# Contraction index of the convolution as column * 8 + row, four A buffers, and the y scratch by block of 8 channels and image

**Profiler page.** The page is one execution under the profiler, slowest core; times in us unless marked ns, Lnnn a source line. Parts: engine busy times, 40 slices in busy tenths (PEclk is TensorE's granted clock), DMA queues, the critical chain, the costliest instruction groups (busy, mean ns, idle before and its releaser), DMA issues.

```text
span 3088.5 us, 50401 instructions
## 1 busy us (share of the span) xinstructions
PE 2849.5 (92%) x17050; PEld 2429.0 (79%) x17050; DVE 1947.8 (63%) x3798; ACT 993.4 (32%) x1901; POOL 346.5 (11%) x303
## 2 busy tenths in 40 slices
PE   8999999999677777879999999999999999999998
PEld 6778877777566666758888888888888888888888
DVE  3466555565566566756667766666667766666674
ACT  5233333333122222233333333333333333343333
POOL 3021011010100000001111111111111111111110
PEclk9999999999888988889999999999999999999997
DMA  3366766767789999751222122122222122111120
GB/s 129 145 158 172 183 189 173 202 186 185 179 224 228 226 228 229 189 190 55 91 85 69 68 92 71 68 68 68 78 95 71 68 77 86 68 68 68 68 69 21
DMA packets 290296, 385.18 MB, mean 125 GB/s; under 512 B 24290, under 2 KB 194018, under 8 KB 284719
## 3 DMA queue, kind: packets, MB, share of 16 engines
q1 hardware_dynamic: 173434, 313.49, 33.8%
q10 hardware_dynamic: 116756, 70.33, 9.8%
HBM read 221.20 MB, written 162.53 MB: 124 GB/s over the span
## 4 chain that ended last, share of the span: by engine, by line
PE 40%; DVE 11%; issue 3%; POOL 1%; ACT 1%; DMA 1%; DVEq 0%; ACTq 0%; POOLq 0%
PE work L1002 20%; PE acc L1002 11%; PE ffn L1002 9%; DVE zh L1239 3%; DVE u L1236 2%; DVE s L1185 2%; DVE r L1181 2%; POOL s L971 1%; DVE zl L1241 1%; ACT u L1123 1%; PE ffn L1027 0%; DMA x<-w_scratch 0%; DVE r L1187 0%; DMA x<-in_fc_wT 0%; DMA x<-in_L_conv_Wo 0%
## 5 line engine op out<-in xcount | busy, mean ns | idle before, releaser
L759 DVE STREAM_TRANSPOSE T<-A 128x672 f32<-128x672 f32 x448 | 346.6, 842 | 188.2 <-DMA A<-rel_kernel 160.0
L1123 ACT ACTIVATE u<-work,bu 128x512 f32<-128x512 f32 (+1 forms) x200 | 136.1, 681 | 842.8 <-PE work L1002 840.4
L1271 DVE TENSOR_TENSOR hl<-hf,hh 128x256 fp32r<-128x256 f32 (+1 forms) x400 | 168.2, 421 | 326.2 <-ACT hh L1143 326.2
L1002 PE MATMUL work<-xth,wu_hi 128*128 128x512 f32 (+1 forms) x800 | 313.8, 392 | 13.1 <-DVE xtl L1168 13.1
L1002 PE MATMUL acc<-wo_hi,zh 128*128 128x512 f32 x784 | 314.0, 401 | 11.6 <-DVE zl L1241 11.6
L599 PE MATMUL psVA<-wv_hi,xthA 128*128 128x512 f32 x784 | 321.0, 409 | 0.0
L599 PE MATMUL psVA<-wv_lo,xthA 128*128 128x512 f32 x784 | 312.9, 399 | 0.0
L1002 PE MATMUL work<-xth,wu_lo 128*128 128x512 f32 (+1 forms) x800 | 312.9, 391 | 0.0
L1002 PE MATMUL work<-xtl,wu_hi 128*128 128x512 f32 (+1 forms) x800 | 312.8, 391 | 0.0
L599 PE MATMUL psVA<-wv_hi,xtlA 128*128 128x512 f32 x784 | 312.4, 398 | 0.0
L1002 PE MATMUL acc<-wo_hi,zl 128*128 128x512 f32 x784 | 310.2, 396 | 0.0
(11 more groups left out here) (133 smaller groups left out, 5700.5 us busy)
## 6 DMA issues: line engine op xcount, KB each, us to landing
y_scratch<-yB SPq DMA_DIRECT2D x128, 392.0 KB, 7.0
y<-y_scratch SPq DMA_DIRECT2D x192, 256.0 KB, 5.1
xA<-in_x SPq DMA_DIRECT2D x98, 256.0 KB, 3.3
xt_scratch<-xtA SPq DMA_DIRECT2D x98, 256.0 KB, 3.4
xt<-xt_scratch SPq DMA_DIRECT2D x24, 1024.0 KB, 7.0
x<-in_x SPq DMA_DIRECT2D x24, 1024.0 KB, 5.0
out<-r SPq DMA_DIRECT2D x24, 1024.0 KB, 5.0
A<-rel_kernel ACTq DMA_DIRECT2D x248, 74.5 KB, 5.7
```

The source lines that it names most:

```text
L759: tr = nc.vector.transpose(turned[:, :, jj], windows)
L1002: mm = nc.tensor.matmul(out, a[p], b[q], start=(first and i == 0), stop=(last and i == 2))
L1123: nc.scalar.activation(u[:, m % 2, 0:n], work[m % 2][:, 0:n], ACT.Silu, bias=bu[:, m:m + 1]).then_inc(u_ready, 1)
L1271: nc.vector.tensor_tensor(hl[:, m % HR, 0:pairs], hf[:, m % 2, 0:pairs], hh[:, m % HR, 0:pairs].bitcast(F32), ALU.subtract).then_inc(hl_re ...
```

**Timings so far.**

- time, median of 3 runs: 3094.24 us (3091.0 to 3100.99)
- profiled execution: 3090.3 us, its span 3088.5 us
- TensorE matmul busy: 2849.5 us (92%)
- VectorE busy: 1947.8 us (63%)
- ScalarE busy: 993.4 us (32%)
- transposes of `convolve` (448): first at 791.1 us, last at 1312.9 us
- stretch 1000 to 1100 us: PE busy 73.16, DVE 58.50, ACT 21.50 us; granted clock 0.88; DMA share 0.92, 227 GB/s
- stretch 1260 to 1300 us: PE busy 36.07, DVE 32.19 us of 40; granted clock 0.87; DMA share 0.60, 150 GB/s
- `groups`, from about 1326 us to the end: waits of 1500 to 3088 us name no DMA; PE busy tenths are 9 throughout
- y<-y_scratch: 192 issues of 256 KB, 5.1 us from issue to landing

**Task.**

```python
u = silu(x @ Wu + bu)                    # x: layer-normed tokens, 12544 x 512
v = silu(x @ Wv + bv)                    # 1024 channels
a = r.reshape(2n-1, 2m-1, heads, hd) * GAMMA ** dist    # a 27 x 27 kernel for each channel, made by a small MLP
y = irfft2(rfft2(v, s=(2n, 2m)) * rfft2(t, s=(2n, 2m)))[:n, :m]   # = sum over (i', j') of a[i-i', j-j'] * v[i', j']
x = x + (u * y) @ Wo + bo
# second half: layer norm, Haar transform, two dense layers with gelu, added to x
```

**Change tried.** Three things change in and around `convolve`.

- The contraction index within a half is now column * 8 + row (the eighth row is padding, 14 x 8 = 112 partitions) where it was row * 16 + column (two columns of padding, 7 x 16 = 112). A 32-partition block so holds 4 columns x 8 rows. The window of A that one partition loads grows from 596 to 745 elements, each transpose reads it with an inner step of 27 elements where it was 1, and v is loaded to every eighth partition.
- A has four buffers. They lie in the place of the first xt tile (and, later, of xt and lln), so the load of xt for the first group moves from `values` to behind the last transpose of `convolve`. The first four A loads are issued late in `values`.
- The y scratch is [128 blocks, 64 images, 8 channels, 196 positions]. A chunk of y is stored by one DMA with 6272 bytes in a row for each partition, where it was two with rows of 784 bytes. In `groups` each load of y is cut at image borders into four DMAs, and SyncE's loop over groups is written out.

```diff
--- before.py
+++ after.py
@@ -52,15 +52,18 @@
 A_ROW = 768
 CC = 16
 CHUNKS = D // CC
+YC = CC // 2
+AR = 4
 VC = P
 V_PIECES = 6
 FIRST_PIECES = (0, 20, 40, 58, IMAGES)
 MORE_PIECES = (0, 22, 43, IMAGES)
 TROWS = ROWS_HALF + SIDE
-PAD = 16
-VP = ROWS_HALF * PAD
+PAD = ROWS_HALF + 1
+VP = SIDE * PAD
 HALF_SIDE = SIDE // 2
-WINDOW = (TROWS + 1) * REL + 2
+COLS = 32 // PAD
+WINDOW = (TROWS + PAD - 2) * REL + SIDE - 2 + COLS
 GT = 4
 GROUPS = -(-TILES // GT)
 LN1_EPS, LN2_EPS, RMS_EPS = 1e-6, 1e-5, 1e-6
@@ -452,11 +455,10 @@
                 src = d["L0_conv_Wu"].rearrange("(k p) n -> p k n", p=P)[:, half * EC // 2:(half + 1) * EC // 2, :]
                 sp.dma_start(wu_stage, src).then_inc(wu_staged, 16)
 
-            def first_xt():
+            def first_A():
                 sp.wait_ge(wu_lo, WU_PARTS)
-                for s in range(2):
-                    sp.wait_ge(xt_stored[s], 16 * (GT // 2))
-                load_xt(sp, env, 0, GT)
+                for i in range(AR):
+                    load_A(sp, env, i, i)
 
 
 
@@ -470,13 +472,11 @@
                 at = before_pair(i)
                 more_pairs(sp, load, done, at)
                 first_v(i)
-                more_pairs(sp, load, at, at + 2)
-                load_A(sp, env, i, i)
-                more_pairs(sp, load, at + 2, at + WU_AFTER)
+                more_pairs(sp, load, at, at + WU_AFTER)
                 first_wu(i)
                 done = at + WU_AFTER
             more_pairs(sp, load, done, done + 6)
-            first_xt()
+            first_A()
             more_pairs(sp, load, done + 6, before_pair(2))
             first_v(2)
             more_pairs(sp, load, before_pair(2), PAIRS)
@@ -660,14 +660,14 @@
     for p in range(ROWS_HALF):
         row = (kh * ROWS_HALF + p) * SIDE
         src = env.v_dram[bass.ds(2 * j + s, 1), row:row + SIDE, b0:b1, :].rearrange("o q b c -> (o q) b c")
-        q.dma_start(env.v[s][p * PAD:p * PAD + SIDE, kh, b0:b1, :], src).then_inc(env.v_loaded[s], 16)
+        q.dma_start(env.v[s][p:p + (SIDE - 1) * PAD + 1:PAD, kh, b0:b1, :], src).then_inc(env.v_loaded[s], 16)
 
 
 def load_A(sp, env, n, par):
 
     rows = env.a_dram.rearrange("(n c) k f -> n (c k) f", c=CC)
     for b in range(4):
-        at = 2 * b * REL
+        at = COLS * b
         src = rows[bass.ds(n, 1), :, at:at + WINDOW].rearrange("o r f -> (o r) f")
         sp.dma_start(env.A[par][b * 2 * CC:(b + 1) * 2 * CC, :], src).then_inc(env.A_loaded[par], 16)
 
@@ -697,7 +697,7 @@
         sem = lambda n: ctx.enter_context(nc.semaphore(n))
         v1 = sb("vB1", [P, 2, IMAGES, VC])
         env.v.append(v1)
-        v, T, A, v_loaded, A_loaded = env.v, env.T, env.A, env.v_loaded, env.A_loaded
+        v, T, v_loaded, A_loaded = env.v, env.T, env.v_loaded, env.A_loaded
         y = [sb(f"yB{i}", [P, HQ, POS]) for i in range(2)]
         ps = [ctx.enter_context(nc.psum_tensor(f"psB{i}", [P, 512], F32)) for i in range(2 * BANKS)]
         y_stored = [sem(f"yB_stored{i}") for i in range(2)]
@@ -712,9 +712,8 @@
         @block.sync
         def _(sp):
             def store_y(n, par):
-                for h in range(2):
-                    dst = env.y_dram.rearrange("(n h q) (b p) -> n h b q p", h=2, q=HQ, p=POS)[bass.ds(n, 1), h]
-                    sp.dma_start(dst.rearrange("o b q p -> (o b) q p"), y[par][h * IMAGES:(h + 1) * IMAGES]).then_inc(y_stored[par], 16)
+                dst = env.y_dram.rearrange("(n h) b q p -> n (h b) (q p)", h=2)[bass.ds(n, 1)]
+                sp.dma_start(dst.rearrange("o r f -> (o r) f"), y[par].rearrange("p q n -> p (q n)")).then_inc(y_stored[par], 16)
 
             def chunk(j, s, tt, first, last):
                 n = 2 * TPV * j + TPV * s + tt
@@ -742,20 +741,22 @@
             for n in (CHUNKS - 2, CHUNKS - 1):
                 sp.wait_ge(y_out, BANKS * (n + 1))
                 store_y(n, n % 2)
+            sp.wait_ge(T_ready, CHUNKS)
+            load_xt(sp, env, 0, GT)
             for s in range(2):
-                sp.wait_ge(y_stored[s], 16 * CHUNKS)
+                sp.wait_ge(y_stored[s], 16 * CHUNKS // 2)
 
         @block.vector
         def _(dve):
             def chunk(j, s, tt, first):
                 n = 2 * TPV * j + TPV * s + tt
                 par = tt % 2
-                dve.wait_ge(A_loaded[par], BLOCKS * 16 * (TPV * j + TPV // 2 * s + tt // 2 + 1))
+                dve.wait_ge(A_loaded[tt % AR], BLOCKS * 16 * (2 * TPV // AR * j + TPV // AR * s + tt // AR + 1))
                 if not (first and n < 2):
                     dve.wait_ge(bank_ready, BANKS * (n - 1))
                 turned = T[par].rearrange("q c (r j k) -> q r j c k", r=TROWS, k=2)
                 for jj in range(HALF_SIDE):
-                    windows = bass.AP(A[par], 2 * jj, [[WINDOW, P], [REL, TROWS], [REL, 2], [1, PAD]])
+                    windows = bass.AP(env.xt_place, tt % AR * WINDOW + 2 * jj, [[env.xt_place.shape[1], P], [REL, TROWS], [1, COLS], [REL, PAD]])
                     tr = nc.vector.transpose(turned[:, :, jj], windows)
                 tr.then_inc(T_ready, 1)
 
@@ -804,10 +805,10 @@
                 n = 2 * TPV * j + TPV * s + tt
                 par = tt % 2
                 if not (first and n < 2):
-                    act.wait_ge(y_stored[par], 32 * (TPV * j + TPV // 2 * s + tt // 2))
-                if not (last and s == 1 and tt >= TPV - 2):
+                    act.wait_ge(y_stored[par], 16 * (TPV * j + TPV // 2 * s + tt // 2))
+                if not (last and s == 1 and tt >= TPV - AR):
                     act.wait_ge(T_ready, n + 1)
-                    load_A(act, env, n + 2, par)
+                    load_A(act, env, n + AR, tt % AR)
                 for qq in range(BANKS):
                     act.wait_ge(bank_ready, BANKS * n + qq + 1)
                     nc.scalar.copy(y[par][:, 2 * qq:2 * qq + 2, ::-1],
@@ -852,7 +853,7 @@
         llh, lll = sb("llh", [P, LC, GP], F32R), sb("lll", [P, LC, GP], F32R)
         hf = sb("hf", [P, 2, GP])
         hh, hl = sb("hh", [P, HR, GP], F32R), sb("hl", [P, HR, GP], F32R)
-        lln = sb("lln", [P, 2, LL])
+        lln = env.xt_place[:, GT * E:GT * E + 2 * LL].rearrange("p (t c) -> p t c", c=LL)
         stat, mv, var, rstd = (sb(n, sh) for n, sh in (("stat", [P, GT, 6]), ("mv", [P, GT, 2]), ("var", [P, GT]), ("rstd", [P, GT])))
         acc = [psum(f"acc{i}") for i in range(GT)]
         work = [psum(f"work{i}") for i in range(2)]
@@ -885,6 +886,7 @@
                 k = slice(i * src.shape[1] // 2, (i + 1) * src.shape[1] // 2)
                 pieces.append((src[:, k, :], hi[:, k, :], lo[:, k, :]))
         WO = 2
+        Y_PARTS = 4
 
         def stage(i):
 
@@ -893,6 +895,17 @@
 
         def tiles(g):
             return max(0, min(GT, TILES - GT * g)) if g >= 0 else 0
+
+        def image_parts(g, nt):
+
+            first, end = g * G, g * G + nt * P
+            cuts = [0] + [POS * b - first for b in range(IMAGES) if first < POS * b < end] + [nt * P]
+            parts = list(zip(cuts[:-1], cuts[1:]))
+            while len(parts) < Y_PARTS:
+                a, b = max(parts, key=lambda q: q[1] - q[0])
+                parts.remove((a, b))
+                parts += [(a, (a + b) // 2), ((a + b) // 2, b)]
+            return sorted(parts)
 
         def halves(g, cur, m):
 
@@ -920,7 +933,11 @@
                 sp.dma_start(in_pairs(x, nt), token_pairs(x_rows, g, nt)).then_inc(x_loaded, 16)
 
             def load_y(g, m, nt):
-                sp.dma_start(y[:, m % YR, 0:nt * P], env.y_dram[m * P:(m + 1) * P, bass.ds(g * G, nt * P)]).then_inc(y_loaded[m % YR], 16)
+                rows = slice(m * P // YC, (m + 1) * P // YC)
+                for a, b in image_parts(g, nt):
+                    image, pos = divmod(g * G + a, POS)
+                    src = env.y_dram[rows, image, :, pos:pos + b - a]
+                    sp.dma_start(y[:, m % YR, a:b], src).then_inc(y_loaded[m % YR], 16)
 
             for i, (src, _, _) in enumerate(pieces):
                 if i == WO:
@@ -951,7 +968,8 @@
                         sp.wait_ge(z_made, halves(g, cur, m + YR + 1))
                         load_y(g + 1, m, nxt)
 
-            iterations(sp, step)
+            for g in range(GROUPS + 2):
+                step(g, tiles(g), tiles(g - 1), tiles(g - 2), tiles(g + 1), g)
             sp.wait_ge(out_stored, 16 * GROUPS)
 
         @block.gpsimd
@@ -1223,7 +1241,7 @@
                         add_sum(g - 2, m, r if prev else xt)
                     if cur:
                         dve.wait_ge(u_ready, DC * g + m + 1)
-                        dve.wait_ge(y_loaded[m % YR], 16 * (DC // YR * g + m // YR + 1))
+                        dve.wait_ge(y_loaded[m % YR], 16 * Y_PARTS * (DC // YR * g + m // YR + 1))
                         if m >= 2:
                             dve.wait_ge(wo_used, (DC - 1) * g + m - 1)
                         elif age:
@@ -1298,13 +1316,13 @@
     env = Env()
     env.a_dram = nc.dram_tensor("rel_kernel", [D, 2, A_ROW], F32).ap()
```

(9 more changed lines are left out.)

**After the run.** Run time went up by 3.0%.

The changed kernel takes 3188.76 us (median, 3187.57 to 3192.26) against 3097.61 us of the kernel before measured beside it: the ratio is 1.0298, 95% interval 1.0276 to 1.0321. It is slower by about 91 us, where 125 us less were forecast.

The account below looks back on a forecast made before the run. The prediction took DMA work, exposed by two A buffers, to bound the convolution; relieving it would cut 523 us to 395, some 125 to 130 us less, giving 2970 us, range 2930 to 3025.

Parts of the forecast that it names:

- I take the transposes to cost the same with an inner step of 27: In the convolution: VectorE's seven transposes stay at 5.4 us a chunk despite the strided read of A.
- the way to a slower time: Strided read makes transposes 1.5 times as long, 8.2 us a chunk; small y pieces starve the groups: 3110 us; slower 0.07.
- The bound before: In the convolution, DMA work bounds the old kernel, about 478 us or 7.5 us a chunk; two A buffers expose it.
- its new price: DMA work of the convolution after the change: some 330 us of all 16 engines, 5.2 us a chunk.
- Its sum, 478 us: The two DMA queues together hold 85% of 16 engines for 560 us, about 478 us.
- the 160 that the forecast gave them: Larger rows of the y store cut its DMA work from about 275 to 115 us of all 16 engines.
- The longer windows of A: Loads of A in the convolution: their longer windows add about 10 us of DMA work.
- The forecast's line of 44 ns a packet and 29 ns a KB: DMA cost estimated from packets, bytes and shares of the two queues and the page, used to price the y store.
- The forecast let the two engines set that pace: Convolution after: transposes at 5.4 us plus handshakes, and TensorE at its lower clock, set about 6.2 us a chunk, 395 us.
- The waits for A: VectorE waits 156 us for A in the old convolution, because of two buffers and full DMA engines.
- 3 us forecast for this and the later load of xt: In the groups, y in pieces of about 512 bytes doubles its DMA work; 3 us for this and later xt.

**Why the prediction was wrong.**

The forecast was 2970 us, some 125 us less than before; it became 3189, about 91 us more.

**The main cause: each VectorE transpose reads A with an inner step of 27 elements, and that makes it 1.75 times as long.** The forecast said "I take the transposes to cost the same with an inner step of 27", and this step failed. Seven transposes make one chunk of 16 channels, and there are 64 chunks. Before, a transpose took 774 ns (346.6 us / 448); after, 1355 ns (607.1 us / 448). A chunk went from 5.4 us of transposes, which were not the bound, to 9.5 us, which are: VectorE was busy 100 us of every 100, and the stage took about 607 us where it had taken 523. Two runs show that this is the cause; both compute another y with the same work. With the inner step alone put back to 1 in the changed kernel, it took 3044.9 us, 144 us less, and a transpose 772 ns. With the inner step of 27 put into the kernel before, with its two A buffers, short windows and old v, it took 3214.3 us, 111 us more, and a transpose 1352 ns. Where A lies, the longer windows and the placing of v have no part in the slow transposes.

**How far a read may step.** In a run that gave each of the seven transposes of a chunk another inner step, steps of 1 and 2 float32 elements took 0.76 us, 3 took 1.05, and 4, 8, 16 and 27 took 1.21 to 1.31. These times fit a cost that goes by how many elements fall within the same 16 bytes: a run of 8 elements touches about 2, 4, 6 and 8 such pieces at steps of 1, 2, 3 and 4, and 8 at all longer steps. This is inferred from the times; runs of 8 at step 1 were as fast as runs of 16, so the length of the run is not what costs. The Trainium skill, "SBUF — State Buffer", section "Door 1: The DMA port swizzle", says that the memory has 16-byte lines, that two hits or more in a line are wanted, and that every access to a new line pays. The trace agrees with the lines and the two hits; its figure that a step of 4 float32 elements is still free does not hold here, where a step of 4 costs the full price, 1.29 us against 0.76, and the measurement decides.

**What the forecast had as the way to a slower time was this mechanism, priced too low.** It took 1.5 times as long a transpose and 8.2 us a chunk, which would just eat the gain, and 3110 us in all; 1.75 times was measured, 9.5 us, beyond the old pace of 8.2. From 5.4 us a chunk, a transpose need only be 1.5 times as long to cost all of the slack of VectorE.

**The bound before was read rightly, its new price was not.** The forecast had the DMA engines as the bound, at 7.5 us a chunk in which all 16 are busy, and expected 5.2 us after the change. Its sum, 478 us, took in part of the groups; over the 64 chunks themselves the queues of SyncE (q1: y stores and v loads) and ScalarE (q10: A loads) held the engines for 87.1% of 523 us, 456 us or 7.1 a chunk. With fast transposes in the changed kernel it is 85.8% of 466 us, 400 us or 6.2 a chunk: 56 us less, where 148 were forecast. The rows are, in this order, of the kernel before (791 to 1314 us), of the changed kernel with the inner step put back (801 to 1267) and of the changed kernel with the old contraction index (799 to 1288), which leaves its four A buffers and its new y scratch (packets, MB, share):

```profile
q1 hardware_dynamic: 73718, 94.77, 74.1%
q10 hardware_dynamic: 11904, 18.94, 13.0%
```

```profile
q1 hardware_dynamic: 17181, 94.78, 68.0%
q10 hardware_dynamic: 11520, 22.90, 17.8%
```

```profile
q1 hardware_dynamic: 17174, 94.75, 71.5%
q10 hardware_dynamic: 11520, 18.32, 14.6%
```

For the same 94.8 MB, SyncE's queue took 388 us before and 350 us with only the y store changed in it: the larger rows were worth 38 us, and not the 160 that the forecast gave them. With v on every eighth partition as well it took 317 us. The longer windows of A cost about 15 us, where 10 were forecast.

Part of this error is the price of a small row. At the end of the stage, where no v is loaded, SyncE's queue took 54.4% of 42 us for the bytes of 6.8 chunks before, 3.4 us a chunk, and 20.2% of 60 us for those of 6.1 chunks after, 2.0 us. The forecast's line of 44 ns a packet and 29 ns a KB, drawn through means of mixed traffic, gave 4.3 and 1.8: the saving was 1.4 us and not 2.5.

```profile
q1 hardware_dynamic: 7153, 5.45, 54.4%
```

```profile
q1 hardware_dynamic: 880, 4.92, 20.2%
```

These are the rows that this rests on: the kernel before from 1270 to 1312 us, and the changed kernel from 1340 to 1400 us. 7153 packets became 880 for nearly as many bytes, and the time a chunk fell by about 40% only. Over the whole stage even that saving did not come: 38 us are 0.6 us a chunk. Why it is smaller beside the v loads is open.

So even without the slow transposes the change would have brought 59 us (3103.6 to 3044.9), not 125: a chunk took 7.3 us with the inner step put back, where 6.2 were forecast. The forecast let the two engines set that pace with nothing else in their way. But the DMA share was still 0.90, a y store took 8.3 us to land, and TensorE waited 40 us for ScalarE's copies into the two y buffers. Which of these sets the pace was not separated.

**What was right, and what was luck.** The waits for A went away: 160 us of VectorE before, none in the changed kernel. But the four buffers and the lighter DMA work, by which the forecast had them go, do not remove them by themselves: with these and the inner step put back they were 53 us, and with the old contraction index 94.5 us. The strided read alone, with two buffers and the old y store, brought them down to 31 us. So that they are gone is in large part luck: VectorE no longer waits for A because its transposes have become slow.

The groups behind the convolution hardly notice that y comes in four pieces: 1766.6 us where it was 1762.4, with 3 us forecast for this and the later load of xt. In all kernels with the four pieces they took 1763.8 to 1767.6 us, and in the two without 1761.1 and 1762.4. Another small term was not in the forecast: the convolution begins 11.9 us later. SyncE needs 11.1 us to issue the last 14 v loads before it when they go to every eighth partition and 5.9 us when they go to neighbours, in the kernels with either read; the first transpose comes about 1 us after the last of them. That is 5 us. The rest is not traced to the change: the kernel before with nothing but the strided read also began 6.9 us later.

**What to carry to other kernels.**

A reordering of an index that saves DMA work may hand the step to an engine. Before it is forecast as free, ask how many elements of the innermost run of each access pattern share 16 bytes: where it was one, the float32 stream transpose here took 1.7 to 1.8 times as long. Then compare with the slack of that engine: here VectorE had 5.4 of 8.2 us a chunk and no more than a factor of 1.5 to give. A price for small DMA rows read from a line through means of mixed traffic came out too high: 2.5 us a chunk of saving, where 1.4 were measured with y stores and A loads only. And even the price read there did not add up beside the v loads, where 0.6 us was left. Last, a wait that a change was to remove can vanish because its engine became slower, so look at the pace too.

**What the runs showed of the hardware that was not expected.**

- A stream transpose of 128 x 672 float32 follows the last after 0.76 us at inner steps of 1 and 2 elements, 1.05 us at 3, and 1.21 to 1.31 us at 4, 8, 16 and 27. Runs of 8 elements are as fast as runs of 16.
- v written to every eighth partition, and A windows a quarter longer: the kernel was 18.5 us faster than the one with v on neighbouring partitions and short windows (3044.9 and 3063.5 us), and moved 259 to 268 GB/s against 236 to 244 at a DMA share of 0.89 to 0.92 in both. Over the 64 chunks SyncE's queue moved the same 94.8 MB in 317 us of 16 engines against 350. The Trainium skill, "SBUF — State Buffer", section "Door 1: The DMA port swizzle", says that a transfer's rate depends on how many of 16 ports its partitions reach, and that four neighbours share one. By it 14 neighbours reach few and 14 at a step of 8 more; the rates fit, but no run here changed the placing alone (the windows of A and the step of v went together), so this stays open.
- Issuing such a DMA takes SyncE longer: 14 issues took 11.1 us with a partition step of 8, and 5.9 us with neighbours.
- Rows of 6272 bytes in place of 784 for the y stores took 1.4 us of 16 engines a chunk off where no v was loaded (3.4 to 2.0), but only 38 us off the queue's 388 over the 64 chunks, 0.6 us a chunk.
